# Regrouping the attention tiles of a sparse graph-attention kernel: groups of 9, 22, 23 and 26 gathered blocks, the light group at both ends

## The diff under test

Only the constant that deals the 16 tiles of each half to groups of four is edited; every order and every wait of the second stage is worked out from it.

```diff
-MEMBERS = ((3, 4, 7, 10), (2, 5, 8, 11), (1, 6, 9, 12), (0, 13, 14, 15))
+MEMBERS = ((13, 14, 15, 12), (2, 3, 5, 7), (1, 4, 6, 8), (0, 9, 10, 11))
 TILES = [b for g in MEMBERS for b in g] + [HALF + b for g in reversed(MEMBERS) for b in g]
 K_OF = [TILE_K[b % HALF] for b in TILES]
 CHUNK0 = [sum(K_OF[:u]) for u in range(NT + 1)]
```

## The computation

```python
x = x + _L0_gnn_ref(_layernorm(x, axis=-1), adj, ...)
...
q = sent_embed @ W_q.T + b_q
k = sent_embed @ W_k.T + b_k
v = sent_embed @ W_v.T + b_v
z = scale * (q @ k.T)
spare_z = z * adj_tensor
spare_z = jnp.where(spare_z == 0.0, jnp.asarray(-10000.0, spare_z.dtype), spare_z)
attn = jax.nn.softmax(spare_z, axis=1)
out = attn @ v
return jax.nn.relu(out)
...
x = x + _L0_ffn_ref(_layernorm(x, axis=-1)[None], ...)[0]
```

## Where the time went without the edit

| what | value |
|---|---|
| time, median of 3 (lowest to highest) | 1033.71 us (1030.31 to 1033.85) |
| time of the profiled execution | 1031.95 us |
| its span | 1030.1 us |
| mean granted clock of TensorE | 0.827 of full speed |
| busy: PE, DVE, ACT, POOL | 691.0, 585.8, 455.4, 544.9 us |
| PE busy in 280 to 680 us (most of the second stage) | 282.04 of 400 us |
| PE busy in 400 to 420 us | 3.96 of 20 us |
| PE busy in 620 to 660 us | 20.00 and 20.00 of 20 us |

### Profiler output for the unedited kernel

One profiled execution on the slowest core, in us unless ns is written; L12 is line 12 of the kernel. 1 busy time (PEld: TensorE's weight loads), 2 busy tenths in 40 slices (PEclk: granted clock), 3 DMA queues, 4 the chain that ended last, 5 costly groups with the idle time before them and its releaser, 6 DMA issues. The chain is left out here.

```text
span 1030.1 us, 10251 instructions
## 1 busy us (share of the span) xinstructions
PE 691.0 (67%) x3174; PEld 333.1 (32%) x3174; DVE 585.8 (57%) x1561; ACT 455.4 (44%) x678; POOL 544.9 (53%) x497
## 2 busy tenths in 40 slices
PE   5674766767300686389589999963668663548997
PEld 2332333334100232134244444431334341223443
DVE  4898747799314573383585877341537558564411
ACT  4766878777300232246173566651562542202200
POOL 3344566478547777725776774000688884621001
PEclk9678889889755798699799999986787776857999
DMA  9999999999126677836886876125636841211000
GB/s 352 400 407 350 346 382 401 394 350 366 44 88 197 198 226 216 206 110 183 228 253 206 257 246 190 62 92 211 220 123 221 297 142 36 82 42 41 1 11 31
DMA packets 81936, 211.41 MB, mean 205 GB/s; under 512 B 13650, under 2 KB 14674, under 8 KB 81364
## 3 DMA queue, kind: packets, MB, share of 16 engines
q1 hardware_dynamic: 58388, 139.82, 36.2%
q0 software_dynamic: 23488, 70.87, 23.6%
HBM read 167.07 MB, written 43.58 MB: 204 GB/s over the span
## 5 line engine op out<-in xcount | busy, mean ns | idle before, releaser
L809 POOL DMA_INDIRECT y_src<-ytab,idx x160 | 160.6, 1004 | 58.9 <-issue 47.8
L389 DVE FIND_INDEX8 raw<-ones,adj_sb 128x8 uint32<-128x1032 f32 x128 | 154.5, 1226 | 0.0
L852 PE MATMUL u_bank<-y_src,diag 128*128 128x512 f32 x320 | 144.8, 600 | 4.2 <-ACT diag L909 4.2
L992 DVE CUSTOM_DVE_ANT_0 dot_junk<-q_src,y_src,rk 128x512 f32<-128x512 f32 x160 | 110.2, 747 | 59.8 <-DMA y_src<-ytab,idx 56.4
L870 PE MATMUL o_bank<-wv,mix_t 128*128 128x512 f16 x384 | 99.0, 413 | 51.7 <-DVE mix_t L1024 51.7
L520 ACT ACTIVATE counted_junk<-adj_sb 128x4096 f16<-128x4096 uint32 x32 | 115.9, 3621 | 14.5 <-DMA adj_sb<-in_adj 14.5
L641 PE MATMUL ps_q<-m_hl,y_t 128*128 128x512 f16 x384 | 107.5, 420 | 11.1 <-issue 6.1
L322 POOL TENSOR_SCALAR y<-xg,mv,rstd 128x512 f32<-128x512 f32 x32 | 67.2, 2101 | 41.2 <-DMA ytab<-y 40.6
L852 PEld LDWEIGHTS u_bank<-y_src,diag 128*128 128x128 f32 x320 | 58.8, 192 | 67.6 <-issue 66.7
L870 PEld LDWEIGHTS o_bank<-wv,mix_t 128*128 128x128 f16 x384 | 37.4, 104 | 104.6 <-DVE mix_t L1024 54.3
L1738 PE MATMUL ps_o<-w2l_hl,light_g_hl 128*128 128x512 f16 x192 | 58.6, 453 | 15.3 <-DVE res L1586 8.7
(11 more groups left out here) (324 smaller groups left out, 1408.7 us busy)
## 6 DMA issues: line engine op xcount, KB each, us to landing
adj_sb<-in_adj SPq DMA_DIRECT2D x32, 2048.0 KB, 12.1
xg<-in_x SPq DMA_DIRECT2D x8, 1024.0 KB, 13.6
ytab<-y SPq DMA_DIRECT2D x32, 256.0 KB, 11.9
qtab<-q SPq DMA_DIRECT2D x32, 256.0 KB, 11.9
x1tab<-x SPq DMA_DIRECT2D x32, 256.0 KB, 3.3
y2ttab<-y_t SPq DMA_DIRECT2D x32, 256.0 KB, 4.6
y_in_t<-y2ttab SPq DMA_DIRECT2D x8, 1024.0 KB, 7.9
res<-x1tab SPq DMA_DIRECT2D x8, 1024.0 KB, 6.6
```

What stands on the lines that cost most here:

```text
L389: last = dve.max_index(raw[:, t // GROUP % 2, t % GROUP, r * FIRST:(r + 1) * FIRST], ones8[:, :], adj_sb[:, t % ADJ, r, :])
L809: pool.indirect_dma_start(out=y_src[:, (CHUNK0[u] + n) % RING, :], out_offset=None, in_=ytab, in_offset=bass.IndirectOffsetOnAxis(ap=idx[: ...
L852: pe.matmul(u_bank[b][:, :], diag[:, (CHUNK0[u] + n) % DIAGS, :], y_src[:, (CHUNK0[u] + n) % RING, :], start=(n == 0), stop=False, skip_gr ...
L992: dve.tensor_tensor_reduce(out=dot_junk[:, c % JUNK], in0=q_src[:, u % QR], in1=y_src[:, c % RING], scale=1.0, scalar=rk[:, TILES[u], SHIF ...
```

## Timing with the edit

Run time went up by 1.7%.

The change made the kernel slower: 1049.66 us, the median of four runs (1049.13 to 1052.53), against 1032.51 us for the kernel before (four runs, 1030.31 to 1033.85). The ratio is 1.0172, with a 95% interval of 1.0147 to 1.0196. The spans of the two profiled executions are 1047.9 and 1030.1 us, so 17.8 us are to be found in the traces.

What follows compares the result with a forecast made beforehand. The attention stage was taken as a lockstep: TensorE waits for VectorE's `low_mix`, which waits for GpSimd's gathers and roots. About 16 - 3 us, less some slack, made 9 us later at the stage's end: 1042 us, range 1027 to 1051.

Steps and rivals of the forecast that it cites:

- the fourth root: GpSimd, behind some 20 transfers after the second 16-block tile's mix: near 577 for 560.40, step 23 near 580 for 564.08.
- the 4 us taken off for slack: Sum at the attention stage's end: 16 - 3, less some slack in the waits, leaves 9 us later.
- The early win: Start of the attention stage: first group needs 9 blocks, not 19; TensorE starts some 13 us sooner, about 14 ahead at step 16.
- The lead was to be zero at step 19: Between heavy groups: tile 16's extra wait halves the lead; third root, behind 26 gathers and copies, comes near 519.98.
- The 57 blocks left behind step 23: Behind step 23, TensorE the limit: 57 blocks to mix against 60, at 0.9 us each, return 3 us.
- The way to the other side: Early 14 us survive the heavy middle, shorter last group keeps it: 1023 us; chance of faster by over 0.5%: 0.2.

## Looking back

### Why the prediction was right in its direction and short in its size

Forecast were 1042 us, slower, within 1027 to 1051. Measured were 1049.66 us, slower, near the upper end: +17 us where +8 was forecast.

The main cause of the measured outcome is that the ring of buffers holds GpSimd two tiles sooner, behind the second tile of 16 blocks, so that 17.0 us more of transfers stand ahead of all that follows, and that this hold ends 6.4 us later. GpSimd gathers into a ring of 43 block buffers and waits at a tile until TensorE has mixed enough of the old ones. The heavy groups hold 26 blocks each in place of 22 (16, 4, 3 and 3 for 16, 2, 2 and 2), and the three tiles 20 to 22 behind them hold 19 in place of 17. With these six blocks more the ring holds GpSimd at tile 22, no longer at tile 24, until the second 16-block tile is mixed; that moment is called the release here. From the release on GpSimd issues its transfers with hardly a pause, and in this stream stand the fourth and the fifth reciprocal root, one short instruction for each group of four tiles, for which VectorE, and through it TensorE, must wait. The release came at 556.87 us in place of 550.46, and the transfers of tiles 22 and 23 took 17.0 us of the stream (first block of tile 22 at 556.87, of tile 24 at 573.83). Together that is 23.4 us, and the fourth and fifth roots of GpSimd are 23.1 and 23.0 us late. Three runs show it from different sides. With the old groups and only tiles 22 and 23 made to wait for the second 16-block tile, the kernel lost 1.2% (1046.15 us). With the old groups and the ring cut to 38, which gives tiles 16, 22, 23 and 24 the waits of the change, and some other tiles longer waits besides, it lost 2.4% (1059.83 us). With the change but the heavy group's old members, so that tile 22 no longer waits for the release and tile 23 still does, it took as long as before (ratio 1.0002, within 0.35%).

That the time still lay inside the range owes something to luck. TensorE's turn behind the fourth root came 7 us later than forecast, and the 4 us taken off for slack did not exist. But 2.5 us of the delay never reached the span of the profiled execution; with them the time would have been over 1051.

Point by point (step s is TensorE's s-th turn in the stage):

- The early win was forecast as a start 13 us sooner, and TensorE 14 us ahead at step 16. It started 11.8 us sooner and was 29.0 us ahead at step 11, where the wait for the first root fell from 24.46 to 3.51 us, 14.6 at step 13, after the wait for the first 16 blocks (16.63 us), and 11.0 at step 16 (465.74 against 476.77). About right.
- The lead was to be zero at step 19, with the third root near 519.98. It was a lag of 4.8 us, with that root at 524.77. Tile 16's first block came 4.4 us sooner than before (466.08 against 470.43, after a ring wait of 15.91 us). Between its last block and the root stood 27 transfers in place of 23 (26 were forecast), and ahead of the eight blocks of tile 20 GpSimd waited another 3.95 us for the ring, a wait that the forecast left out and that the kernel before did not have. This term was mis-sized by 5 us, and it is a costly one, since it moves the release: with the third root alone put one tile forward, behind tile 19, its wait of 11.88 us in VectorE vanished, the release came 11.6 us sooner, and so did all that followed, down to the last step (1039.69 us, ratio 1.0043 in place of 1.0172).
- The fourth root was to come near 577 and step 23 to start near 580; measured were 583.54 and 587.22. The transfers ahead of the root were counted rightly (21 of them, 26.7 us from release to root, where some 20 were forecast), but the release was taken to stay where it was, near 550, and it came 6.4 us later.
- The fourth root was named as what carries the delay on, with TensorE as the limit behind step 23. In the changed kernel TensorE does lose its time there (16.40 us of wait before step 23, then none before the value matmuls until 1.34 us at the last step). But as the cause that step failed. With that root alone moved ahead of tiles 23 and 24, step 23 started 16.3 us sooner and the stage ended only 2.8 us sooner, because the fifth root, 62 us behind the release, then held step 27 for 8.30 us (1050.97 us, no gain). The carrier is GpSimd's stream of transfers; the root is only where it meets VectorE first.
- The 57 blocks left behind step 23 in place of 60 were to return 3 us. From step 23 to step 37 took 112.1 us in place of 115.0, so 2.9 us less: 3.1 were lost by step 28, where the heavier tiles are mixed, and 6.0 won behind it. Right.
- "Less some slack in these waits": the sum took off some 4 us for slack. There was none to use; the stage ended 20.3 us late, and 17.8 of them reached the span, as the part behind it took 348.6 us in place of 351.1.

The way to the other side, that the early lead survives the heavy middle, did not come true, and with the heavy group's old members it did not either: there the first root was as early as 403.79 (424.81 before), and the last step still started at 682.73 against 679.03 us before.

From the release to the fifth root GpSimd was busy for 47.34 of 63.14 us with 46 starts of transfers and the fourth root, with some 0.3 us of issue ahead of a start and one ring wait of 2.50 us, so it had hardly a pause, while the DMA engines were at a share of 0.74. A gathered block took 3.9 us from issue to landing (the median), and one start some 1.25 us, about a third of that. The Trainium skill, "DMA: Bandwidth & Descriptors", section "Issuing engines are not separate DMA queues", says that the time a sequencer needs to start a DMA is usually small beside the DMA itself. This case's trace differs, and the measurement decides. With only the ring cut from 43 to 38 buffers, TensorE's idle time before the value matmuls went from 51.7 to 75.6 us. The Trainium skill, "Perfetto Trace Analysis", section "Optimization Strategy", says that a gap that repeats on the engine that should be busy can mean too few buffers for the next tile. That run agrees.

### What to carry to other kernels

Where a ring of buffers holds the loader until a large tile is used up, what counts is which tile stands first at that gate: every small tile that is moved behind it can add its whole transfer time, here 17.0 us for two, to all that follows. A short instruction (here a root of 1.7 us) that sits in the same engine's order behind long runs of transfers is a wait for whoever needs it; moving it one tile forward won 1.3% here, while moving the next one, which looked worse in the trace with 14.38 us of wait, won nothing, since the stream behind it was unchanged. The lead of 29 us at the start of this pipeline was worth nothing, as it did not pass the last gate, so the sum is best followed gate by gate to the end of the stage.

### What the runs showed of the hardware

A long wait of TensorE cost a little more than its length. In the 17 us before step 23 after the change TensorE ran 0.81 us and the granted clock was 0.58 on the mean; the 12 value matmuls that followed took 5.30 us at a granted clock of 0.50 (1.2 GHz), while the same 12 took 2.76 us in steps that followed without a pause, at a clock of 1.00 (2.4 GHz). So that late start cost 2.5 us in these matmuls on top of the wait of 16.40 us; after a wait of 1.34 us, at the last step, the same 12 still took 2.76 us.

The part of the kernel behind the stage's last value matmuls, the same in all kernels, took between 347.9 and 354.3 us in the profiled executions of the eight kernels, so a difference of some 3 us at the stage's end need not show in the time of one execution.
